# Eight-core attention and FP4 feed-forward layer: residual sum kept in SBUF, norm shared by ScalarE and VectorE, another order of attention's work, earlier w_q load, last store in halves

## The edit

- The residual sum is written to SBUF, over the own rows, and not into the PSUM bank. ScalarE's two copies of it (c_kept) go away.
- VectorE adds the epsilon to the variance; GpSimd keeps the power and gains a shift, -mean * rstd. The norm of the first own tile goes to ScalarE, that of the second is split: one half of the columns to VectorE, the other to ScalarE.
- In the first gate product the chunks of the first half of the transposed rows go ahead, so that TensorE waits there for two of the three high parts, and for the third one half a pass later.
- The slots of nearly all pieces in AT are new, and AFTER_A, from which two banks of PSUM are shared out, is 26 instead of 22. The warm-up products of TensorE are other in number.
- w_q is loaded ahead of the rope table. The rows of the last own tile are added and stored in two halves.

The diff, with ten of the tables of slots that change:

```diff
-AFTER_A = 22
+AFTER_A = 26
 AT = {
...
-    "deviation": (0, 0, 0, 0, 0, 4, 5, 8),
+    "deviation": (2, 2, 2, 2, 2, 11, 16, 22),
-    "xn": (0, 4, 5, 6, 8, 10, 13, 17),
+    "xn": (0, 1, 2, 2, 9, 10, 15, 21),
-    "k_transposed": (4, 4, 5, 10, 12, 15, 18, 20),
+    "k_transposed": (3, 3, 5, 6, 10, 16, 26, 28),
-    "w_q_hi": (7, 7, 7, 7),
+    "w_q_hi": (2, 6, 6, 6),
-    "piece": (11, 11, 12, 12, 15, 15, 17, 18, 19, 19, 21, 22, 22, 23, 23, 23, 24, 24, 25, 27, 28, 30, 30, 34, 35,
-        37, 39, 40, 40, 41, 43, 45, 45, 45, 45, 47, 49, 53, 53, 53),
+    "piece": (7, 7, 10, 10, 11, 12, 17, 19, 20, 21, 22, 24, 26, 27, 29, 30, 30, 31, 31, 33, 36, 38, 40, 41, 41,
+        42, 44, 45, 47, 47, 47, 48, 48, 48, 49, 50, 52, 52, 57, 57),
-    "row_max": (34, 34, 37, 38, 40, 40, 40, 40, 40, 40, 43, 44, 44, 44, 44, 46, 46, 47, 52, 52, 54, 54, 55, 57,
-        57, 57, 58, 59, 59, 59, 59, 59, 59, 59, 62, 62, 63, 63, 63, 64),
+    "row_max": (25, 26, 27, 28, 29, 32, 33, 33, 33, 33, 33, 35, 40, 40, 43, 43, 43, 43, 43, 47, 49, 49, 51, 52,
+        52, 52, 53, 54, 54, 54, 54, 54, 54, 55, 55, 56, 56, 56, 62, 63),
-    "key": (16, 16, 19, 21, 21, 22, 23, 23, 25, 27, 28, 32, 36, 37, 40, 40, 42, 43, 45, 45, 46, 47, 47, 49, 51,
-        52, 52, 54, 54, 56, 56, 58, 59, 59, 64, 64, 66, 66, 67, 67),
+    "key": (13, 16, 18, 20, 21, 25, 26, 27, 30, 32, 32, 36, 41, 42, 44, 44, 46, 46, 48, 48, 50, 50, 52, 53, 53,
+        57, 57, 59, 59, 61, 61, 62, 62, 63, 63, 64, 64, 65, 66, 66),
-    "exp": (26, 29, 29, 32, 32, 34, 38, 40, 45, 45, 48, 50, 50, 50, 50, 50, 52, 52, 52, 52, 52, 53, 53, 54, 54,
-        54, 54, 55, 56, 58, 58, 59, 59, 60, 61, 61, 61, 61, 61, 61),
+    "exp": (30, 32, 33, 34, 34, 36, 38, 39, 39, 40, 40, 41, 41, 41, 42, 42, 42, 42, 45, 45, 45, 45, 45, 45, 46,
+        49, 49, 50, 50, 50, 50, 52, 52, 52, 52, 52, 53, 53, 53, 54),
-    "pv": (20, 20, 22, 23, 23, 23, 25, 28, 28, 32, 39, 39, 43, 43, 43, 43, 46, 46, 46, 46, 51, 51, 51, 53, 54,
-        54, 55, 55, 58, 58, 64, 64, 64, 65, 66, 66, 68, 68, 68, 68),
+    "pv": (18, 21, 21, 30, 30, 30, 35, 35, 35, 39, 42, 42, 45, 45, 47, 47, 51, 51, 51, 51, 53, 53, 57, 57, 57,
+        59, 59, 62, 62, 62, 62, 63, 63, 64, 64, 65, 67, 67, 67, 67),
-    "c_deviation": (60, 62),
+    "c_deviation": (69, 69),
-    "c_x": (67, 67),
+    "c_x": (70, 70),
-    "c_xn": (67, 67, 67),
+    "c_xn": (70,),
-    "c_kept": (64, 66),
+    "c_xn_act": (63, 67),
...
@@ -366,10 +366,15 @@
         C_PARTS = ((0, 0, KV_HEADS), (1, 0, 2), (1, 2, 3), (1, 3, 4))
 
         C_NORM = ((0, 0, KV_HEADS), (1, 0, 2), (1, 2, 4))
-
-        def norm_parts(t):
-
-            return [n for n, part in enumerate(C_NORM) if part[0] == t]
+        NORM_BY_VECTOR, NORM_BY_SCALAR = (1,), (0, 2)
+
+        def normed(n):
+            if n in NORM_BY_VECTOR:
+                return c_xn, NORM_BY_VECTOR.index(n) + 1
+            return c_xn_act, NORM_BY_SCALAR.index(n) + 1
+
+        def out_parts(t):
+            return ((0, D),) if t < OWN_TILES - 1 else ((0, D // 2), (D // 2, D // 2))
 
         def c_groups(n):
...
@@ -428,7 +433,7 @@
 
 
 
-        WARM_START, WARM_TILES, WARM_NORM, WARM_SPLIT = 17, (13, 6, 0), 14, 3
+        WARM_START, WARM_TILES, WARM_NORM, WARM_FIRST, WARM_SPLIT = 13, (12, 4, 0), 6, 4, 1
 
         def xt_part(buf, n):
 
@@ -492,8 +497,8 @@
             sp.dma_start(w_piece(w_raw, False), wkv_in).then_inc(w_dma[False], 16)
             for n in range(1, HALF):
                 load_keys(n)
+            sp.dma_start(w_piece(w_raw, True), wq_in).then_inc(w_dma[True], 16)
             sp.dma_start(rope[:], rope_in).then_inc(rope_dma, 16)
-            sp.dma_start(w_piece(w_raw, True), wq_in).then_inc(w_dma[True], 16)
             for n in range(HALF, KEY_TILES):
                 load_keys(n)
@@ -515,10 +520,14 @@
                     sp.dma_start(x_own[:].rearrange("p (n d) -> p n d", n=OWN_TILES),
                                  x_own_in.rearrange("(n p) d -> p n d", p=P)).then_inc(own_dma, 16)
                     sp.dma_start(dn_s[:], dn_scales_in).then_inc(dn_s_dma, 16)
+            stored = 0
             for t in range(OWN_TILES):
-                sp.wait_ge(d_out, t + 1)
-                sp.dma_start(out[t * P:(t + 1) * P, :], rows_of(True, t)).then_inc(out_dma, 16)
-            sp.wait_ge(out_dma, 16 * OWN_TILES)
+                for first, cols in out_parts(t):
+                    stored += 1
+                    sp.wait_ge(d_out, stored)
+                    sp.dma_start(out[t * P:(t + 1) * P, first:first + cols], rows_of(True, t)[:, first:first + cols]
+                                 ).then_inc(out_dma, 16)
+            sp.wait_ge(out_dma, 16 * stored)
 
         @block.gpsimd
@@ -544,21 +553,21 @@
             pool.wait_ge(pool_consts, 13)
             pool.tensor_copy(ident_r[:], ident[:]).then_inc(pool_consts, 1)
 
-            def inverse_deviation(n, mean_sem, veps_sem, rstd_sem):
-                pool.wait_ge(mean_sem, n + 1)
-                pool.tensor_scalar(var_eps[:, n:n + 1], mean_var[:, 2 * n + 1:2 * n + 2], EPS, None,
-                                   ALU.add).then_inc(veps_sem, 1)
+            def inverse_deviation(n, veps_sem, rstd_sem, shift_sem):
                 pool.wait_ge(veps_sem, n + 1)
                 pool.tensor_tensor(rstd[:, n:n + 1], var_eps[:, n:n + 1], minus_half[:],
                                    ALU.pow).then_inc(rstd_sem, 1)
+                pool.wait_ge(rstd_sem, n + 1)
+                pool.tensor_scalar(shift[:, n:n + 1], mean_var[:, 2 * n:2 * n + 1], rstd[:, n:n + 1], -1.0, ALU.mult,
+                                   ALU.mult).then_inc(shift_sem, 1)
 
             def phase_a(j):
 
                 for n in at("deviation", j):
-                    inverse_deviation(n, a_mean, a_veps, a_rstd)
-                    pool.wait_ge(a_rstd, n + 1)
-                    pool.tensor_scalar(shift[:, n:n + 1], mean_var[:, 2 * n:2 * n + 1], rstd[:, n:n + 1], -1.0, ALU.mult,
-                                       ALU.mult).then_inc(a_shift, 1)
+                    pool.wait_ge(a_mean, n + 1)
+                    pool.tensor_scalar(var_eps[:, n:n + 1], mean_var[:, 2 * n + 1:2 * n + 2], EPS, None,
+                                       ALU.add).then_inc(a_veps, 1)
+                    inverse_deviation(n, a_veps, a_rstd, a_shift)
@@ -631,7 +640,7 @@
                 for u in at("max_parts", s):
                     maximum_parts(u)
                 for t in at("c_deviation", s):
-                    inverse_deviation(t, c_mean, c_veps, c_rstd)
+                    inverse_deviation(t, c_veps, c_rstd, c_shift)
                 for k in at("w_low", s):
                     weight_low(*EARLY[k])
 
@@ -751,9 +760,12 @@
                         act.wait_ge(a_proj, ITEMS)
                     act.activation(lhs_chunks(lhs_hi, t, groups[0], groups[-1] + 1),
                                    chunked(bank(item_bank("c_at", n), cols, first)), ACT.Copy).then_inc(c_at_hi, 1)
-                for t in at("c_kept", s):
-                    act.wait_ge(c_xn, norm_parts(t)[-1] + 1)
-                    act.activation(rows_of(True, t), bank(item_bank("c_proj", t)), ACT.Copy).then_inc(c_kept, 1)
+                for k in at("c_xn_act", s):
+                    n = NORM_BY_SCALAR[k]
+                    t = C_NORM[n][0]
+                    act.wait_ge(c_shift, t + 1)
+                    act.activation(strided(xn[t][:], n), strided(rows_of(True, t), n), ACT.Identity,
+                                   bias=shift[:, t:t + 1], scale=rstd[:, t:t + 1]).then_inc(c_xn_act, 1)
                 for n in at("c_xt_hi", s):
                     act.wait_ge(c_xt_ps, n + 1)
@@ -955,16 +967,20 @@
                     dve.tensor_tensor(lo, chunked(bank(item_bank("c_at", n), cols, first)), f32(hi),
                                       ALU.subtract).then_inc(c_at_lo, 1)
                 for t in at("c_x", s):
-                    x = bank(item_bank("c_proj", t))
+                    x = rows_of(True, t)
                     dve.wait_ge(c_proj, t + 1)
                     dve.wait_ge(own_dma, 16)
-                    dve.tensor_tensor(x, rows_of(True, t), x, ALU.add).then_inc(c_x, 1)
+                    dve.tensor_tensor(x, x, bank(item_bank("c_proj", t)), ALU.add).then_inc(c_x, 1)
                     dve.wait_ge(c_x, t + 1)
                     moments(x, t, c_stats, c_mean)
-                for n in at("c_xn", s):
+                    dve.wait_ge(c_mean, t + 1)
+                    dve.tensor_scalar(var_eps[:, t:t + 1], mean_var[:, 2 * t + 1:2 * t + 2], EPS, None,
+                                      ALU.add).then_inc(c_veps, 1)
+                for k in at("c_xn", s):
+                    n = NORM_BY_VECTOR[k]
                     t = C_NORM[n][0]
                     dve.wait_ge(c_rstd, t + 1)
-                    dve.tensor_scalar(strided(xn[t][:], n), strided(bank(item_bank("c_proj", t)), n), mean_var[:, 2 * t:2 * t + 1], rstd[:, t:t + 1],
```

(116 more changed lines are left out.)

## The computation

```python
x = x + attention(layernorm(x), wq, wk, wv, wo)      # x: (2, 1024, 512) f32, causal, rope,
                                                     # 16 query heads, 4 key/value heads of 32
x = x + ffn(layernorm(x), gate, up, down)            # MLP 4096, weights packed as 4-bit codes

def ffn(x):
    gate, up = x @ Wg.T, x @ Wu.T                    # Wg, Wu, Wd: NVFP4 value * scale per block of 32
    gelu = tanh(0.79788 * (gate + 0.044715 * gate**3)) * gate * 0.5 + gate * 0.5
    return (gelu * up) @ Wd.T
```

## Where the time went without the edit

| | us |
|---|---|
| time before, median of 3 runs | 255.89 |
| lowest and highest of the three | 238.39, 255.99 |
| the profiled execution's own time | 238.91 |
| its span, core 0 (slowest) | 237.2 |
| spans of the other seven cores | 235.8 to 236.6 |
| granted TensorE clock, mean by core | 0.997 to 1.000 |
| busy: TensorE / VectorE / ScalarE / GpSimd | 230.1 / 185.8 / 164.7 / 180.5 |
| GpSimd gu_lo, 32 pieces of 128x1024 | 76.6 (2414 ns each) |
| GpSimd dn_lo, 16 pieces of 128x1024 | 38.5 (2408 ns each) |
| GpSimd act_lo, 16 pieces of 128x512 | 20.8 (1302 ns each) |
| last add of the own rows, 128x512, VectorE, from 234.03 us | 0.69 |
| output stores, 2 of 256 KB, issue to landing | 2.0 (median) |

### Its profile

One profiled execution on the slowest core, in us unless ns is written; L12 is line 12 of the kernel. 1 busy time (PEld: TensorE's weight loads), 2 busy tenths in 40 slices (PEclk: granted clock), 3 DMA queues, 4 the chain that ended last, 5 costly groups with the idle time before them and its releaser, 6 DMA issues.

```text
span 237.2 us, 4600 instructions; the slowest of 8 cores (235.8 to 237.2 us)
## 1 busy us (share of the span) xinstructions
PE 230.1 (97%) x1605; PEld 193.7 (82%) x1605; DVE 185.8 (78%) x351; ACT 164.7 (69%) x253; POOL 180.5 (76%) x195
## 2 busy tenths in 40 slices
PE   7999799999999999999999999999999999999994
PEld 2479699776766657699999999998999999999983
DVE  1498899998956374899999999999999999773332
ACT  2595897887677855488778877887797786663230
POOL 6326992735546665539999999999999999999830
DMA  6997973100000022055254225522441310000002
GB/s 127 288 302 233 274 276 114 66 0 3 0 3 1 3 85 93 0 133 174 82 148 177 87 93 180 180 63 115 180 177 34 146 44 0 4 0 0 3 0 88
DMA packets 7206, 23.56 MB, mean 99 GB/s; under 512 B 784, under 2 KB 912, under 8 KB 6928
## 3 DMA queue, kind: packets, MB, share of 16 engines
q1 hardware_dynamic: 7184, 23.27, 30.4%
HBM read 22.74 MB, written 0.52 MB: 98 GB/s over the span
## 4 chain that ended last, share of the span: by engine, by line
POOL 29%; PE 29%; issue 28%; DVE 6%; DMA 3%; ACT 2%; POOLq 1%; SPq 0%; ACTq 0%
POOL gu_lo L592 13%; PE psum L1152 8%; POOL act_lo L652 7%; POOL dn_lo L592 6%; PE psum L1035 5%; PE psum L1126 5%; PE psum L1108 4%; DMA x_keys<-in_x_keys 3%; PE psum L1097 1%; DVE w_lo L811 1%; PE psum L1246 1%; PE psum L1019 1%; DVE lhs_lo L836 1%; POOL rstd L552 1%; POOL k_nat L580 1%
## 5 line engine op out<-in xcount | busy, mean ns | idle before, releaser
L592 POOL TENSOR_TENSOR gu_lo<-w,gu_hi 128x1024 fp32r<-128x1024 f32 x32 | 76.6, 2414 | 5.1 <-ACT gu_hi L725 5.1
L1035 PE MATMUL psum<-q_stacks,gu_hi 128*128 128x256 f32 x512 | 69.0, 277 | 0.1
L1035 PEld LDWEIGHTS psum<-q_stacks,gu_hi 128*128 128x128 f32 x512 | 64.3, 188 | 1.8 <-ACT q_stacks L759 0.5
L725 ACT ACTIVATE gu_hi<-w 128x1024 fp32r<-128x1024 f32 x32 | 33.8, 1056 | 12.1 <-DVE w L929 11.4
L1035 PE MATMUL psum<-q_stacks,gu_lo 128*128 128x256 f32 x256 | 39.6, 277 | 0.0
L592 POOL TENSOR_TENSOR dn_lo<-w,dn_hi 128x1024 fp32r<-128x1024 f32 x16 | 38.5, 2408 | 0.8 <-ACT dn_hi L725 0.8
L929 DVE TENSOR_TENSOR w<-values,psum 128x1024 f32<-128x1024 fp8e5 x28 | 33.9, 1212 | 2.4 <-POOL gu_lo L592 1.1
L1035 PEld LDWEIGHTS psum<-q_stacks,gu_lo 128*128 128x128 f32 x256 | 33.9, 188 | 0.0
L740 ACT ACTIVATE probs<-psum 128x512 f32<-128x512 f32 (+1 forms) x40 | 20.5, 550 | 8.6 <-PE psum L1126 6.3
L1246 PE MATMUL psum<-dn_hi,act_hi 128*128 128x512 f32 x64 | 26.1, 408 | 0.2 <-POOL act_lo L652 0.2
L1246 PE MATMUL psum<-dn_hi,act_lo 128*128 128x512 f32 x64 | 25.3, 395 | 0.0
(11 more groups left out here) (123 smaller groups left out, 444.9 us busy)
## 6 DMA issues: line engine op xcount, KB each, us to landing
codes<-in_codes SPq DMA_DIRECT2D x16, 768.0 KB, 5.4
gu_s<-in_gu_scales SPq DMA_DIRECT2D x16, 256.0 KB, 3.5
x_keys<-in_x_keys SPq DMA_DIRECT2D x8, 256.0 KB, 9.4
w_raw<-in_wq SPq DMA_DIRECT2D x1, 1024.0 KB, 10.9
wo_raw<-in_wo SPq DMA_DIRECT2D x1, 1024.0 KB, 7.6
w_raw<-in_wkv SPq DMA_DIRECT2D x1, 512.0 KB, 6.1
x_own<-in_x_own SPq DMA_DIRECT2D x1, 512.0 KB, 10.4
out<-x_own SPq DMA_DIRECT2D x2, 256.0 KB, 2.0
```

What stands on the lines that cost most here:

```text
L592: pool.tensor_tensor(low_part_of(q, m), weight_slot(q, m)[:], f32(high_part(q, m)), ALU.subtract).then_inc(w_lo_part, 1)
L725: act.activation(high_part(q, m), weight_slot(q, m)[:], ACT.Copy).then_inc(w_hi_part, 1)
L1035: mm = pe.matmul(dst, lhs(a, c), rhs(b, c), start=k == 0 and c == 0, stop=k == len(passes) - 1 and c == DC - 1)
```

## Measured

The kernel needs nearly the same time, 0.21% less.

| | before | after |
|---|---|---|
| time, median, us | 238.78 | 238.17 |
| runs | 22 | 22 |
| profiled execution, time, us | 238.91 | 238.29 |
| its spans on the eight cores, us | 235.8 to 237.2 | 235.2 to 236.5 |
| mean of the eight spans, us | 236.39 | 235.90 |

The ratio after to before is 0.9979, with a 95% interval of 0.9971 to 0.9987: 0.5 us faster, where 2.6 us were forecast. The median of 255.89 us that stands ahead of the prediction came from two executions in which the program was disturbed; more runs brought it to 238.78 us, and ratios here leave such executions out.

What follows compares the result with a forecast made beforehand. GpSimd's low parts, busy 115.18 of 116 us from 110 to 226 us, were out of reach. Norm 0.9, last store 0.2 and attention 1.5 us sum to 2.6 us: from 238.9 to 236.3 us, range 233.4 to 239.2 us.

Steps and rivals of the forecast that it cites:

- the norm of the own rows: Between attention and the feed-forward part: epsilon, split norm and low parts were together to save 0.9 us.
- the last store: At the kernel's end: adding and storing in halves, the last store moving half the bytes, was to save 0.2 us.
- the new order of attention: In attention: new order and earlier w_q were to recover 1.5 us of TensorE's waits; called the large unknown.
- the 3 us of waits: In attention: waits hidden in TensorE's busy time, estimated at some 3 us from two rows of value products.
- the epsilon on VectorE: In the norm: the epsilon took 0.22 us and two crossings to GpSimd; moving it was to save 0.2 us.
- The low parts: In the norm: three low parts, 1.35 us, were to bunch less with the first tile's out of the way; 0.3 us.
- The share with ScalarE: Second tile's norm: ScalarE takes one half after waiting for the shift; second half some 0.4 us earlier.
- The copies: In the norm: the removed copies were not what GpSimd waited for, so no saving was counted.
- The feed-forward part: After the norm: its pieces stay as they are and it only starts earlier, so the c steps' saving comes through whole.

## Afterwards

### Why the forecast of 2.6 us was wrong

The change made the kernel 0.5 us faster (ratio 0.9979, interval 0.9971 to 0.9987), because the norm of the own rows gained 0.33 us and the last store 0.15 us, while the new order of attention, for which 1.5 us had been forecast, gave the slowest core nothing. With this order and the new loads put into the kernel before, and nothing else changed, the kernel took 0.4 us more (ratio 1.0018); with everything changed but them it had the whole gain (ratio 0.9981). The main cause is that TensorE is bound by its own products in attention, and no run shows the 3 us of waits that the order was to fill. With 16 of the products of queries and keys made twice in its middle, 3.0 us of work, the last product of the own rows' projection came 3.12 us later and the kernel took 2.7 us more. Waits that stay in place while TensorE comes later would have taken some of it in. Waits that move along with its products would not: the wait for three clips of the exponentials stood 3.0 us later in that kernel, and there 0.58 us lay between two value products in it and in the changed kernel alike, where 0.16 us is usual. How much the clips cost was measured by leaving them out: 0.53 us.

**The step that failed: waits were read into rows of different shapes.** The forecast compared two rows of the chain of waits, sixteen value products in 1.88 us and twenty in 1.67 us, and took the difference for a wait. The groups of the same two stretches with shapes kept apart say what the rows were (the kernel before, core 0; behind the count stand the busy time in us and the mean of one in ns, and as products overlap, it is the counts and shapes that matter here). The sixteen:

```profile
L1152 PE MATMUL psum<-probs,v_parts 128*64 128x256 f32 x16 | 1.9, 385 | 0.0
```

The twenty:

```profile
L1152 PE MATMUL psum<-probs,v_parts 128*64 128x256 f32 x8 | 1.0, 380 | 0.0
L1152 PE MATMUL psum<-probs,v_parts 128*64 128x192 f32 x4 | 0.5, 352 | 0.0
...
L1152 PE MATMUL psum<-probs,v_parts 128*64 128x128 f32 x4 | 0.4, 272 | 0.0
L1152 PE MATMUL psum<-probs,v_parts 128*64 128x64 f32 x4 | 0.3, 220 | 0.0
```

Sixteen full ones are 4096 columns, 2.18 in a nanosecond; the twenty are 8*256 + 4*192 + 4*128 + 4*64 = 3584 columns, 2.15 in a nanosecond. Both run at the same rate. That both might hold the same wait is excluded by the starts of the single products: they go in pairs, and a pair takes 0.216 us with 256 columns, 0.162 us with 192, 0.109 us with 128 and 0.055 us with 64 (medians); in each of the two stretches only the first pair took more, by 0.05 us. The Trainium skill ("TensorE: Matmul & The Clock Gate", Back-to-back issue gap) has the isolated distance of two products grow with their columns, 0.216 us for 512; the trace agrees that it grows, with 0.234 us for 512 columns of the score products, 0.118 us for 256 and 0.060 us for 128. The same section gives about 131 ns for a sustained stream of 512 columns, and nothing here comes near that. The 3 us of waits, and half of them to be had, rested on this reading alone; no row gives the figure.

**What the new order did.** The first value product came at 43.6 us instead of 46.4 us (means of the cores), and the last one ended at 87.3 us instead of 87.0 us. The key tiles had been put behind: the last projection of phase a came 21.96 us behind the first rotated keys, and not 19.81 us. The same products were made in another sequence. From the first rotated keys to the end of the projection the new order took 73.84 us and the old one 73.50 us. The changed kernel reached those keys 0.36 us sooner, and so the two about cancel. Over more executions of kernels with either order, an estimate from their spans gives the new one 0.3 us in the mean of the eight cores, and under 0.1 us on the slowest: with nothing new but the order and loads the spans of one execution lay 1.9 us apart, and 1.4 us in the kernel before. Why the cores spread is not tested. A wait was also made new: TensorE waited for three clips, in work from 80.16 us on, and with all clips left out that stretch became 0.53 us shorter. That is the only wait for another engine in attention that an experiment here sized.

**w_q ahead of rope** landed w_q at 12.9 us instead of 14.5 us, but its last low part was made at 20.3 us instead of 19.0 us, as VectorE had other pieces ahead of it in its order. With the two loads put back the ratio was 0.9982, with an interval of 0.9971 to 0.9994, no different from 0.9979. A load that lands before its consumer's turn comes is no gain.

**The norm: 0.33 us where 0.9 us were forecast.** Of its three terms, the epsilon on VectorE saved 0.11 us and not 0.2 us (on the slowest core GpSimd's power started 0.28 us and not 0.39 us behind the mean). The low parts, no longer three in a row, saved 0.40 us (the last one ended 1.44 us behind the last normed half, and not 1.84 us), a little over the 0.3 us forecast. The share with ScalarE saved nothing where 0.4 us were forecast: its half was ready 2.07 us after the mean, while VectorE's second half had been ready after 2.00 us. As the epsilon's 0.11 us is in the 2.07 us, the share cost 0.18 us, and 0.11 + 0.40 - 0.18 gives the 0.33 us. The forecast had put ScalarE beside VectorE and left out that GpSimd takes 0.40 us for the shift after the power, and ScalarE 0.62 us for a half for which VectorE, now reading SBUF, takes 0.41 us. With both halves on VectorE the last one was ready after 1.60 us; the time of that kernel, 0.9979 with an interval of 0.9966 to 0.9992, can't tell it from the changed one. The Trainium skill ("VectorE: DVE Perf Modes", The TRN2 errata) puts VectorE's fixed cost 62 cycles higher when it reads PSUM than when it reads SBUF, and ScalarE's 52 cycles lower. VectorE's half went from 0.53 us (PSUM) to 0.41 us (SBUF) here, the same way and by more; no run has ScalarE do this step from PSUM.

What put the first tile's low part ahead of the others was in part something that the forecast left out. TensorE makes some products there whose results nobody uses (warm-up products), 14 in the kernel before and 6 in the changed one. Before (core 0) and after (core 5):

```profile
94.63 3.19 PE L1019 MATMUL psum<-mask_q,ident_bf 128*128 128x512 bf16 x14
96.39 0.78 DVE L967 TENSOR_SCALAR xn<-psum,mean_var,rstd 128x512 f32<-128x512 f32 x1
97.66 1.37 PE L1210 MATMUL psum<-ident,xn 128*128 128x128 f32 x8
```

```profile
94.54 1.47 PE L1037 MATMUL psum<-mask_q,ident_bf 128*128 128x512 bf16 x6
95.64 0.81 ACT L767 ACTIVATE xn<-x_own,shift,rstd 128x512 f32<-128x512 f32 x1 [1.06 <-POOL shift L561]
96.51 0.75 PE L1231 MATMUL psum<-ident,xn 128*128 128x128 f32 x4 [0.50 <-ACT xn L767]
```

Before, the first tile's norm was ready at 97.17 us, and its transposes came only behind the 14 products, 0.49 us later; after, they follow the norm by 0.06 us. So the warm-up products held the first tile back, and its low part then stood in front of the other two. No run changes their number alone, so how the 0.40 us divides between them and ScalarE's norm of the first tile is open.

**The copies.** It was right that ScalarE's copies of the residual sum were not waited for in the kernel before. With the new order and the old c steps they were: that kernel was 0.4 us slower than the one before (ratio 1.0018, interval 1.0007 to 1.0029), 0.38 us of it between the mean and the last low part, where the new slots give the first tile's transposes the bank that its copy frees. By the start times the wait for the copy is 0.28 us of it; the rest is not explained, and neither was tested by itself.

**The feed-forward part and the end** were as forecast. From its first gu_lo to the last add it took 130.25 us and before 130.16 us, so what the norm saved came through. The store in halves saved 0.15 us of the 0.2 us forecast: from the last add to the end 2.32 us instead of 2.47 us.

What stays open: with the wait for the clips gone, the trace can't say how much of the time that TensorE needs over its products' columns is fixed cost and how much is waits that no order here changed.

### What to carry to other kernels

Before a difference between two rows is called a wait, divide both by their columns, with the shapes kept apart. On an engine that seems full, a cheap test is to add work in the middle: if the end moves by all of it, there are no waits that an earlier start of that work could fill. Waits for results that follow from the engine's own work move along and stay unseen; to size those, leave the other engine's step out. When a step is shared out to a second engine, compare when the later half is ready, with the other engine's own preparation in it, and not the sum of the work. Look at every core too: an order can help the mean of the cores and not the slowest. And try a new order together with the placement of buffers that it brings: a copy that was free in one order can hold the bank in the next.

### What was not expected of the hardware

VectorE's norm of half a tile (128x256, two of each four columns) took 0.53 us from PSUM and 0.41 us from SBUF, and ScalarE took 0.62 us for the same from SBUF.
